# Graph attention with layer norm: one sum moved in GpSimd's order, and another last row

**Profile.** The page is one execution under the profiler, slowest core; times in us unless marked ns, Lnnn a source line. Parts: engine busy times, 40 slices in busy tenths (PEclk is TensorE's granted clock), DMA queues, the critical chain, the costliest instruction groups (busy, mean ns, idle before and its releaser), DMA issues.

```text
span 871.9 us, 13887 instructions
## 1 busy us (share of the span) xinstructions
PE 862.6 (99%) x4900; PEld 786.8 (90%) x4900; DVE 606.4 (70%) x1591; ACT 497.7 (57%) x947; POOL 650.0 (75%) x480
## 2 busy tenths in 40 slices
PE   9999999999999999999999999999999999999996
PEld 6989899898998989999898998989989899998996
DVE  5867757677676776767767576776767767576676
ACT  5755656556465554655647465564655646566453
POOL 4988877888778778787778778787787877867431
PEclk9999999999999999999999999999999999999999
DMA  8242624326152361724426253361624516243141
GB/s 322 76 146 70 213 81 146 121 103 212 49 177 89 118 197 50 212 89 128 152 82 205 78 170 97 108 207 49 191 78 133 179 64 207 94 142 125 44 139 49
DMA packets 46869, 113.10 MB, mean 130 GB/s; under 512 B 5200, under 2 KB 5200, under 8 KB 42576
## 3 DMA queue, kind: packets, MB, share of 16 engines
q1 hardware_dynamic: 46800, 112.22, 39.8%
HBM read 78.64 MB, written 33.55 MB: 129 GB/s over the span
## 4 chain that ended last, share of the span: by engine, by line
PE 98%; DVE 1%; ACT 0%; issue 0%; POOLq 0%; POOL 0%
PE vs_psum L451 30%; PE vs_psum L467 21%; PE vs_psum L442 19%; PE q_psum L442 14%; PE out_psum L484 3%; PE out_psum L479 3%; PE out_psum L487 3%; PE vs_psum L377 1%; PE out_psum L364 0%; PE q_psum L364 0%; PE out_psum L482 0%; PE vs_psum L353 0%; DVE moving_lo L849 0%; PE q_psum L357 0%; ACT x_hi L528 0%
## 5 line engine op out<-in xcount | busy, mean ns | idle before, releaser
L673 POOL TENSOR_TENSOR x_lo<-xT_raw,x_hi 128x1024 fp32r<-128x1024 f32 x61 | 146.0, 2404 | 83.3 <-ACT x_hi L528 62.5
L572 ACT ACTIVATE x_rows<-x_rows,shift,rstd 128x512 f32<-128x512 f32 x127 | 104.1, 820 | 128.2 <-DVE shift L904 128.1
L704 POOL TENSOR_TENSOR t_lo<-t_sum,t_hi 128x1024 fp32r<-128x1024 f32 x62 | 148.9, 2412 | 37.3 <-ACT t_hi L536 37.3
L451 PE MATMUL vs_psum<-moving_hi,x_hi 128*128 128x384 f32 x512 | 171.7, 335 | 0.0
L451 PE MATMUL vs_psum<-moving_lo,x_hi 128*128 128x384 f32 x512 | 171.5, 335 | 0.0
L451 PE MATMUL vs_psum<-moving_hi,x_lo 128*128 128x384 f32 x512 | 171.4, 335 | 0.0
L710 POOL TENSOR_TENSOR moving_lo<-tmp,moving_hi 128x512 fp32r<-128x512 f32 (+1 forms) x96 | 119.2, 1261 | 40.5 <-ACT moving_hi L549 40.5
L467 PE MATMUL vs_psum<-moving_hi,x_hi 128*128 128x256 f32 x512 | 143.7, 281 | 1.1 <-DVE moving_lo L849 1.1
L467 PE MATMUL vs_psum<-moving_hi,x_lo 128*128 128x256 f32 x512 | 144.4, 282 | 0.0
L467 PE MATMUL vs_psum<-moving_lo,x_hi 128*128 128x256 f32 x512 | 144.3, 282 | 0.0
L549 ACT ACTIVATE moving_hi<-tmp 128x512 fp32r<-128x512 f32 (+1 forms) x128 | 77.8, 610 | 74.9 <-DVE tmp L812 74.6
(11 more groups left out here) (120 smaller groups left out, 1988.7 us busy)
## 6 DMA issues: line engine op xcount, KB each, us to landing
xT_raw<-xT SPq DMA_DIRECT2D x32, 1024.0 KB, 5.4
x_rows<-rows SPq DMA_DIRECT2D x128, 256.0 KB, 3.8
y_rows<-x_rows SPq DMA_DIRECT2D x128, 256.0 KB, 2.9
adj<-adjT SPq DMA_DIRECT2D x32, 256.0 KB, 4.4
wqk_raw<-wqkT SPq DMA_DIRECT2D x4, 512.0 KB, 5.4
w_raw<-w SPq DMA_DIRECT2D x1, 1024.0 KB, 11.9
```

The source lines that it names most:

```text
L451: mm = nc.tensor.matmul(vs_psum[:, E % 2, V0:V0 + LEFT], data[:, slot, i, E % PACK, :], mov[:, i, 0:3, :], start=(n == 0), stop=(n == 3 * ...
L572: nc.scalar.activation(x_rows[:, E % RING, :], x_rows[:, E % RING, :], ACT.Identity, bias=shift[:, c:c + 1], scale=rstd[:, c:c + 1]).then_ ...
L673: nc.gpsimd.tensor_tensor(x_lo[:, g % 3, 2 * part:2 * part + 2, :, :], xT_raw[:, 2 * part:2 * part + 2, :, :], f32(x_hi[:, g % 3, 2 * part ...
L704: nc.gpsimd.tensor_tensor(t_part(t_lo, u, g, 2 * part), t_sum[:, 2 * part:2 * part + 2, :, :], f32(t_part(t_hi, u, g, 2 * part)), ALU.subt ...
```

**Old kernel.**

- time, median of 3: 873.44 us
- profiled execution: 873.82 us, span 871.9 us
- PE busy: 862.6 us (99%)
- DVE busy: 606.4 us (70%)
- ACT busy: 497.7 us (57%)
- POOL busy: 650.0 us (75%)
- chain that ended last: PE 98%, DVE 1%
- mean DMA rate: 130 GB/s

**Reference program.**

```python
output = jnp.einsum('bni,io->bno', feature, weight)
q = jnp.einsum('bni,io->bno', feature, wq)
k = jnp.einsum('bni,io->bno', feature, wk)
alpha = jnp.einsum('bno,bmo->bnm', q, k)
alpha = jnp.maximum(alpha, 0.0) * (graph != 0).astype(alpha.dtype)
alpha = jax.nn.softmax(alpha, axis=1)
gnn = jnp.einsum('bnm,bmo->bno', alpha, output)
x = _layernorm(x + gnn, axis=-1)
```

**Modification.** Two parts. In the first two-group unit GpSimd's third sum of x stands ahead of its two low parts of q', and its fourth behind VectorE's two. At the end GpSimd and VectorE make a 128 x 128 identity; TensorE adds the last element's x to the attention by eight matmuls with it, high and low part of each 128-column chunk; v of the last element is split in two pieces (columns 384 to 511 ahead of 0 to 383); statistics read the sum in PSUM, ScalarE copies it to SBUF, and VectorE normalises it in two halves, each stored by a transfer of its own. VectorE instead of ScalarE normalises the row before the last. New semaphores and the two new tiles are left out below.

```diff
@@ -296,9 +306,18 @@
                 g, e = divmod(E, PACK)
                 sp.dma_start(x_rows[:, E % RING, :], rows[g, :, e * D:(e + 1) * D]).then_inc(rows_loaded[E % RING], 16)
 
+            def store_last():
+
+                E = ELEMENTS - 1
+                g, e = divmod(E, PACK)
+                for h in range(2):
+                    sp.wait_ge(y_last_done, h + 1)
+                    sp.dma_start(out[g, :, e * D + h * D // 2:e * D + (h + 1) * D // 2],
+                                 x_rows[:, E % RING, h * D // 2:(h + 1) * D // 2]).then_inc(y_stored[E % RING], 16)
+
             def store(E):
-                if E == ELEMENTS - 1:
-                    sp.wait_ge(y_last_done, 1)
+                if E == ELEMENTS - 2:
+                    sp.wait_ge(y_late_done, 1)
                 else:
                     sp.wait_ge(y_done, E + 1)
...
@@ -487,6 +508,31 @@
                     mm = nc.tensor.matmul(out, probs_hi[:, E % 2, :], v_lo[:, E % 2, :], start=False, stop=True)
                 mm.then_inc(out_summed, 1)
 
+            def attend_last():
+
+                E = ELEMENTS - 1
+                slot = E // PACK % 3
+                pe.wait_ge(h_done, E - 1)
+                pe.wait_ge(identity_done, 1)
+                out = out_psum[:, E % 2, :]
+                for i in range(CH):
+                    for n, data in enumerate((x_hi, x_lo)):
+                        nc.tensor.matmul(out_psum[:, E % 2, i * P:(i + 1) * P], data[:, slot, i, E % PACK, :],
+                                         identity[:, :], start=(i == 0 and n == 0), stop=False, skip_group_check=True)
+                pe.wait_ge(last_v_hi_done, 2)
+                pe.wait_ge(probs_hi_done, E + 1)
+                nc.tensor.matmul(out, probs_hi[:, E % 2, :], v_hi[:, E % 2, :], start=False, stop=False,
+                                 skip_group_check=True)
+                pe.wait_ge(probs_lo_done, E + 1)
+                nc.tensor.matmul(out, probs_lo[:, E % 2, :], v_hi[:, E % 2, :], start=False, stop=False,
+                                 skip_group_check=True)
+                pe.wait_ge(last_v_lo_done, 1)
+                nc.tensor.matmul(out_psum[:, E % 2, LEFT:D], probs_hi[:, E % 2, :], v_lo[:, E % 2, LEFT:D],
+                                 start=False, stop=False, skip_group_check=True)
+                pe.wait_ge(last_v_lo_done, 2)
+                nc.tensor.matmul(out_psum[:, E % 2, 0:LEFT], probs_hi[:, E % 2, :], v_lo[:, E % 2, 0:LEFT],
+                                 start=False, stop=True, skip_group_check=True).then_inc(last_summed, 1)
+
             for u in range(LAST + 1):
                 here = elements(u)
                 if u == 0:
@@ -517,7 +563,7 @@
                     else:
                         left(E)
                         attend(E - 1)
-            attend(ELEMENTS - 1)
+            attend_last()
 
...
@@ -553,6 +599,18 @@
                 act.wait_ge(right_summed, E + 1)
                 act.wait_ge(alpha_done, E + 1)
                 nc.scalar.activation(v_hi[:, E % 2, :], vs_psum[:, E % 2, V0:V0 + D], ACT.Copy).then_inc(v_hi_done, 1)
+
+            def split_last_v(columns):
+
+                E = ELEMENTS - 1
+                a, b = columns
+                if a == LEFT:
+
+                    act.wait_ge(right_summed, E + 1)
+                    act.wait_ge(alpha_done, E + 1)
+                else:
+                    act.wait_ge(left_summed, E + 1)
+                nc.scalar.activation(v_hi[:, E % 2, a:b], vs_psum[:, E % 2, V0 + a:V0 + b], ACT.Copy).then_inc(last_v_hi_done, 1)
 
             def exponentials(E):
                 c = E % COLS
@@ -652,8 +710,13 @@
                     if e >= 4:
                         normalise(here[e - 4])
                     exponentials(E)
+                    if E == ELEMENTS - 1:
+                        split_last_v((LEFT, D))
                     split_probs(E)
-                    split_v(E)
+                    if E == ELEMENTS - 1:
+                        split_last_v((0, LEFT))
+                    else:
+                        split_v(E)
                     if u == 0 and e == 1:
                         split_x(2, 0)
                         split_x(2, 1)
@@ -663,8 +726,13 @@
                         split_x(2 * u + 2, e - 4)
                     if 0 < u < LAST - 1 and e >= 6:
                         split_t(2 * u + 2, e - 6)
-            for E in elements(LAST)[:-1]:
-                normalise(E)
+            normalise(elements(LAST)[0])
+            normalise(elements(LAST)[1])
+
+            last = ELEMENTS - 1
+            act.wait_ge(rows_loaded[last % RING], 16 * (last // RING + 1))
+            act.wait_ge(stats_done, ELEMENTS)
+            nc.scalar.activation(x_rows[:, last % RING, :], out_psum[:, last % 2, :], ACT.Copy).then_inc(last_copied, 1)
 
         @block.gpsimd
         def _(pool):
@@ -754,10 +822,9 @@
                         split_c(u, 0, which)
                     sum_t(g, 0)
                     sum_t(g, 1)
+                    sum_t(g, 2)
                     split_c(u, 1, 22)
                     split_c(u, 1, 21)
-                    sum_t(g, 2)
-                    sum_t(g, 3)
                 else:
                     if more:
                         sum_t(g, 0)
@@ -770,9 +837,13 @@
                         split_c(u, 0, which)
                     split_c(u, 1, 22)
                     split_c(u, 1, 21)
+                if u == LAST:
+                    nc.gpsimd.iota(index[:, :], [[-1, P]], base=0, channel_multiplier=1).then_inc(index_done, 1)
                 if more:
 
                     pool.wait_ge(c_lo_late, 2 * u)
+                    if u == 1:
+                        sum_t(g, 3)
                     split_x(g, 0)
                     split_x(g, 1)
                     split_t(g, 0)
@@ -878,6 +949,13 @@
                 dve.wait_ge(v_hi_done, E + 1)
                 nc.vector.tensor_tensor(v_lo[:, E % 2, :], vs_psum[:, E % 2, V0:V0 + D], f32(v_hi[:, E % 2, :]),
                                         ALU.subtract).then_inc(v_lo_done, 1)
+
+            def split_last_v(columns):
+                E = ELEMENTS - 1
+                a, b = columns
+                dve.wait_ge(last_v_hi_done, 1 if a == LEFT else 2)
+                nc.vector.tensor_tensor(v_lo[:, E % 2, a:b], vs_psum[:, E % 2, V0 + a:V0 + b], f32(v_hi[:, E % 2, a:b]),
+                                        ALU.subtract).then_inc(last_v_lo_done, 1)
 
             def residual(E):
                 dve.wait_ge(rows_loaded[E % RING], 16 * (E // RING + 1))
@@ -1007,30 +1085,42 @@
                         make_mask(UNITS[u][1])
 
             tail = elements(LAST)
+            last = tail[3]
             residual(tail[1])
-            mask_scores(tail[3])
-            find_max(tail[3])
+            mask_scores(last)
+            find_max(last)
             statistics(tail[1])
-            invert_sum(tail[3])
+            dve.wait_ge(index_done, 1)
+            nc.vector.tensor_scalar(identity[:, :], index[:, :], 0.0, None, ALU.is_equal).then_inc(identity_done, 1)
             mean_variance(tail[1])
-            split_probs(tail[3])
+            invert_sum(last)
+            split_last_v((LEFT, D))
+            residual(tail[2])
             add_eps(tail[1])
-            residual(tail[2])
+            split_probs(last)
+            statistics(tail[2])
             find_shift(tail[0])
-            statistics(tail[2])
-            split_v(tail[3])
+            find_shift(tail[1])
             mean_variance(tail[2])
             add_eps(tail[2])
-            find_shift(tail[1])
-            residual(tail[3])
-            statistics(tail[3])
-            mean_variance(tail[3])
-            add_eps(tail[3])
-            find_shift(tail[2])
-            dve.wait_ge(rstd_done, ELEMENTS)
-            c = tail[3] % COLS
-            nc.vector.tensor_scalar(x_rows[:, tail[3] % RING, :], x_rows[:, tail[3] % RING, :], mean_var[:, c, 0:1],
-                                    rstd[:, c:c + 1], ALU.subtract, ALU.mult).then_inc(y_last_done, 1)
+            split_last_v((0, LEFT))
+            c = last % COLS
+            dve.wait_ge(last_summed, 1)
+            nc.vector.bn_stats(stats[:, c, :], out_psum[:, last % 2, :]).then_inc(stats_done, 1)
+            mean_variance(last)
+            add_eps(last)
+
+            def normalise(E, columns):
+                c = E % COLS
+                dve.wait_ge(rstd_done, E + 1)
+                return nc.vector.tensor_scalar(x_rows[:, E % RING, columns], x_rows[:, E % RING, columns], mean_var[:, c, 0:1],
+                                               rstd[:, c:c + 1], ALU.subtract, ALU.mult)
+
+
+            normalise(tail[2], slice(0, D)).then_inc(y_late_done, 1)
+            dve.wait_ge(last_copied, 1)
+            normalise(last, slice(0, D // 2)).then_inc(y_last_done, 1)
+            normalise(last, slice(D // 2, D)).then_inc(y_last_done, 1)
 
 
 def kernel(x, adj, L0_gnn_weight, L0_gnn_wq, L0_gnn_wk):
```

(15 more changed lines are left out.)

**Outcome.** The kernel needs nearly the same time, 0.21% less.

The changed kernel takes 871.75 us (median of 15 runs, 871.24 to 872.37) where the kernel before, run beside it, takes 873.52 us (873.11 to 874.1). The ratio is 0.9979, with a 95% interval of 0.9973 to 0.9986: 1.8 us less, or 0.21%. The forecast was 871.4 us, in a range of 870.7 to 872.5. The profiled execution took 872.06 us with a span of 869.9 us (869.92 to the hundredth, against 871.86 before); PE is again busy 99% of it.

A forecast was written before the change was run, and what follows sets the result against it. TensorE was taken to bound the kernel except at the two places changed. From 873.44 us, less 1.3 for the first gap and 0.7 for the end, the forecast was 871.4 us, range 870.7 to 872.5.

The forecast's parts named there:

- the stall in the first two-group unit: First pair of groups: TensorE's wait for VectorE's last low parts of q goes, -1.3 us.
- The reason given for it: First pair of groups: VectorE's two SBUF subtractions took 3.37 us beside POOL's third and fourth sums; reordered, end by about 66.8.
- The second term: Kernel end: residual add leaves VectorE, previous row's store no longer starts beside the last, last transfer halved; -0.7 us, uncertain by 0.5.
- The rival that was named: Both places: costly identity matmuls, low part of v delayed, ScalarE's late split returns the gap; 874.0 us, slower given 0.02.

**Why the prediction was right.**

**The main cause is the stall in the first two-group unit, and it went as forecast.** TensorE stood still for 1.14 us, and had to fill up again, because VectorE's last two low parts of q took 3.37 us with two of GpSimd's sums beside them. With the third sum ahead and the fourth behind, they take 1.29 us and TensorE has no wait there. With the sums moved alone the kernel took 872.19 us against 873.67 us, 1.5 us less, and in the trace the stretch from there to the last split of v shrank from 798.79 to 797.41 us, by 1.38 us. The forecast had put this term at 1.3 us, read from the gap between two matmul starts.

**The reason given for it was right too.** With the third sum early but the fourth still beside VectorE, the low parts took 2.59 us and 0.61 of the 1.38 us came back. The two engines took turns: in that run VectorE's first low part ended 0.55 us after GpSimd's low part ahead of it and the second 0.55 us after GpSimd's sum, and that sum took 1.77 us instead of 1.29. The Trainium skill, "SBUF — State Buffer", section "SBUF: two separate sides", states that VectorE and GpSimd share a pair of SBUF ports as an exclusive lock held for a whole instruction, which a VectorE operation with two SBUF inputs needs when GpSimd reads SBUF. The trace agrees: 3.37 us before, with two sums in the way (1.30 us each by themselves), is two low parts of 0.65 us and about 2.1 us of waiting. The forecast had allowed for VectorE's first low part to overlap GpSimd's own for half a microsecond: in the profiled execution of the changed kernel they did not meet, in the four other runs with both sums moved they did for 0.3 to 0.4 us, the pair took 1.48 to 1.55 us, and TensorE waited in none of them.

**What the fourth sum delayed behind it did no harm.** ScalarE's split of that sum ended at 69.05 us (69.2 forecast), and TensorE reached the next use of v at 71.31 us without a wait. Nothing of the 1.4 us was given back in the 797 us that follow, since TensorE waits for nothing there.

**The second term, 0.7 us for the end, came out near in size, but not by its parts, and that is luck.** The forecast had VectorE's statistics start about level and gave the stores no price, so no sum stood behind the 0.7. In the profile the end is 0.82 us shorter (8.04 to 7.22 us from the last split of v): 0.80 us from the earlier statistics and 0.52 from the stores, less 0.50 lost on the way. The changed kernel also spends on average 0.13 us more outside its span. With the end changed alone the timed kernel was 0.4 us faster, with an interval from 1.4 us faster to 0.2 us slower, so the timed runs by themselves do not show this term.

- The forecast had the last product end 0.3 to 0.8 us later than before. It ended where it had, 1.87 us behind the last split of v instead of 1.88. A 128-column matmul started every 0.11 us, as often as one of 256 columns, so the eight with the identity took 0.84 us, hidden while v was being split; the mask of the identity took 0.21 us; and the low part of the last 384 columns started 0.18 us later but was 0.12 us shorter. So the statistics started 0.80 us earlier, not about level.
- The forecast did not see that VectorE's normalisation of the row before the last meets GpSimd's last power (the inverse deviation) on SBUF: the power took 0.78 us instead of 0.55. With ScalarE normalising that row it took 0.55 us again and the end was 0.22 us shorter. This looks like the turn-taking of the first stretch a second time: the two were beside each other for 0.37 us and the power grew by 0.23, much as VectorE's first low part grew by 0.22 us when it met GpSimd for 0.36. Which port they meet on no run here shows. The start behind the power was 0.08 us later, and the two halves took 0.19 us more than one normalisation.
- The stores were read correctly in part. The row before the last no longer being stored beside the last one was worth 0.46 us. The halves, which the forecast also counted on, gave 0.06 us and cost 0.18: with the last row normalised and stored whole the end was 7.11 us long instead of 7.22. The Trainium skill, "DMA: Bandwidth & Descriptors", section "Anatomy of one DMA — SWDGE (gpsimd) path", gives a transfer issued from GpSimd a fixed cost of about 2 us and a part that grows with its size. These transfers are issued from SyncE, another path, and their trace has the same shape with a smaller fixed part: 1.9 us for 128 KB and 2.2 us for 256 KB, from which about 1.6 us would be fixed (an estimate from these two medians).

**The sum.** The profiled executions differ by 1.76 us (873.82 to 872.06): 1.38 in the first stretch and 0.82 at the end, less 0.26 for a later start and 0.18 outside the span. The last two scatter from execution to execution. With the averages outside the span, 1.38 + 0.82 - 0.13 = 2.1 us, against 2.0 us forecast (873.44 to 871.4) and 1.8 us measured (873.52 to 871.75, interval 1.2 to 2.4 us). The forecast lay 0.35 us below the measured median; with an interval this wide nothing more can be read from that. The rival that was named, narrow matmuls costing several times a wide one and the gap coming back, did neither.

**What to carry to other kernels.**

When an operation on VectorE that reads two SBUF tensors is much slower in one place than in its others (here 1.7 us against 0.69), look at what GpSimd does at the same moment, and move GpSimd's work in its own order rather than speeding anything up. Near the end of a kernel the same holds for tiny operations: work put into VectorE's idle time beside GpSimd's last step overlapped it for 0.37 us and made it 0.23 us longer. Before halving a last store, check whether its time is mostly fixed and whether another store is issued just ahead of it; taking the neighbour away gave 0.46 us, and halving 0.06, less than the 0.18 us that the second normalisation cost.

**What the runs showed that was not expected.**

- TensorE's start varies from execution to execution. Its first four full float32 matmuls took between 1.98 and 3.22 us in eight profiled executions, at a granted clock of 1.00 throughout, and the whole trace behind them is shifted by up to 1.0 us (the first cut at 64.39 to 65.40 us). That is more than the end of this change is worth. Cutting the trace at instructions behind it made effects of 0.1 us readable from single executions, where eleven timed runs could not tell 0.4 us from nothing. What sets it was not tried.

The first matmuls in the kernel before, and with the row before the last by ScalarE:

```profile
4.68 2.66 PE L357 MATMUL q_psum<-wqk_raw 128*128 128x512 f32 x4
```

```profile
4.46 1.98 PE L375 MATMUL q_psum<-wqk_raw 128*128 128x512 f32 x4
```

- The time of an execution lies 1.8 to 2.2 us above its span. For the kernel before it is anywhere from 1.84 to 2.13 us over 21 executions; for the changed kernel it is larger and narrower, 2.13 to 2.20 us over 15. With the last row stored whole it was 1.89 us in one execution, so the second transfer of that row may be what the changed kernel pays for, but that is not shown; seven semaphores that nothing uses gave 2.09 us, within the scatter of the kernel without them.
